# Contracting 64 rows instead of 128 in the first attention's score and maximum products, with heads paired across the halves of TensorE's array

## The chip, the core and the metric

The kernel runs on one core of a Trainium2 chip. The metric is the device time of one execution in microseconds (us); smaller is better. A core has five engines that run side by side and meet through semaphores: TensorE (PE; its loads of weights are shown as PEld), VectorE (DVE), ScalarE (ACT), GpSimd (POOL) and SyncE (SP), which issues the DMAs. TensorE writes to the 8 banks of the accumulation memory `ps` (128 partitions x 512 floats each), and VectorE and ScalarE read them from there.

## The reference

Two transformer layers with modulation: attention and a mixture of experts in each, for 1024 tokens of width 256. The change is in the attention of the first layer: 32 query heads of width 8 in 8 groups, where the 4 query heads of a group share a key head and a value head.

```
q = (X @ Wq).reshape(B, S, 32, 8).transpose(0, 2, 1, 3)
k = (X @ Wk).reshape(B, S, 8, 8).transpose(0, 2, 1, 3)
v = (X @ Wv).reshape(B, S, 8, 8).transpose(0, 2, 1, 3)
k = jnp.repeat(k, 4, axis=1)
v = jnp.repeat(v, 4, axis=1)
scores = jnp.einsum('bhqd,bhkd->bhqk', q, k) / np.sqrt(8)
weights = jax.nn.softmax(scores, axis=-1)
out = jnp.einsum('bhqk,bhkd->bhqd', weights, v)
return out.transpose(0, 2, 1, 3).reshape(B, S, 256) @ Wo
```

The softmax takes the maximum of each row off before the exponential.

## The kernel before, in words

The program is a row of stages, each a block in which every engine has its own list of instructions: load and turn the input, norm, first attention (`attention0_heads`, `attention0_output`), norm, experts, norm, second attention (`attention1`), norm, experts, store. The change is in `attention0_heads` alone.

That stage handles 16 units (`UNITS`): 8 groups of heads (g) times two halves of the queries (qh, 512 each). Queries and keys are split in a high and a low part. For each group, the queries of its four heads lie in one operand of 128 rows (`qa` and `qb`, L434 and L435), 32 rows (`QUAD`) to a head: 24 rows of parts of the head's 8 channels, and in `qb` two rows more that carry the negated row maximum. The keys `kk` (L393) have one slot of 128 rows per head, in which only that head's 32 rows are filled and the other 96 are zero. So one full product over 128 rows gives the scores of one head. GpSimd fills the four slots of a group (L839 to L841) from `krep`.

Each unit is worked through in two passes.

- *Maxima* (`max_blocks`, L597 to L610). For a tile of 128 queries (j), a head (h) and half of the keys, one product gives 128 queries x 512 keys in one bank. That is a block; a unit has 32 (`BLOCKS`). Blocks are made in groups of two and one in turn (`MAX_SIZE`), the groups of two into banks 4 and 5, those of one into bank 6; VectorE reduces a group with one instruction (`find_max`, L787). A group is not begun until the group two places earlier, which had the same banks, is reduced (`m_bank`). When a unit's blocks are done, `split_max` (L792 to L802) reduces the two halves of the keys, and writes the negated maximum as a high and a low part to `m4`. `spread_q_max` (L586) builds `qb` from that.
- *Scores* (`scores`, L612 to L620). For a tile of 128 keys (kt, 8 steps in a unit), a product for each head gives 128 keys x 512 queries in one bank. Two heads make a pair in banks 0 and 1 or 2 and 3; ScalarE takes the exponential of a pair with one instruction (L762), and the next pair may have these banks when that is done. The values products (`values`, L622 to L634) follow two steps later (`LAG`): four heads, each on 32 columns of the array, in plain 32-bit floats, all into bank 7.

TensorE's order is written out by hand (L663 to L682). In each step: at some steps first an extra (the turn of the last unit's outputs into a maximum bank at step 4, the keys of a coming group at step 1 of some units, `spread_q` at step 3, `spread_q_max` at step 6); then a group of maximum blocks, the scores of heads 0 and 1, a group, the scores of heads 2 and 3, any group that is left, and the values of two steps before. The maxima run 42 blocks ahead of the scores: those 42 (a unit and `LEAD`) are made in a lead ahead of the first step, beside the projections, and each step then adds four on average, in two or three groups. TensorE takes its list in order, so that a wait in it holds everything behind it.

Of the kernel before, what the change touches and what calls it, by code (L numbers as in the profile page):

```python
# [6 lines left out]
F32 = mybir.dt.float32  # L7
F32R = mybir.dt.float32r
BF16 = mybir.dt.bfloat16
ACT = mybir.ActivationFunctionType  # L10
# [404 lines left out]
def attention0_heads(nc, chip, att):  # L415
# [9 lines left out]
    SCALE = float(DH) ** -0.5  # L425
    BLOCKS = GQ * NJ
    SCORE_BANKS, MAX_BANKS, MAX_SIZE, PVB = (0, 2), (4, 6), (2, 1), 7
    QA_STEP, QB_STEP, TURN_STEP = 3, 6, 4
    with ExitStack() as ctx:
# [7 lines left out]
        ot = chip.sb("ac_ot", [P, 2, HALF], ctx=ctx)  # L437
        part = chip.sb("ac_mxp", [P, 2, 4 * GQ, NH], ctx=ctx)
        nm = chip.sb("ac_nm", [P, 2, 4, GQ], ctx=ctx)
# [8 lines left out]
        def group_of(u):  # L448
            return u // NH, u % NH

        JOBS = [(t, half) for t in (4, 0, 1, 2, 3) for half in range(NH)]
# [28 lines left out]
        for u in range(UNITS):  # L480
            for kt in range(STEPS):
                if kt == REP_STEP and u % NH == 0 and KREPS <= u // NH + 3 < KV_HEADS:
                    s_take(("rep", u // NH + 3))
                if kt == QA_STEP and u + 2 < UNITS:
                    s_take(("qa", u + 2))
                if kt == QB_STEP and u + 1 < UNITS:
                    s_take(("qb", u + 1))
                for h in range(0, GQ, 2):
                    s_take((u, kt, h))

# [30 lines left out]
        def exps_done(u, kt):  # L521

            return s_place[u, kt, GQ - 2][0] + 1

        @block.tensor
        def _(pe):
# [70 lines left out]
            def max_blocks(x):  # L597

                bank = m_bank(x)
                for i in range(m_place[x][1]):  # L600
                    u, p = divmod(x + i, BLOCKS)
                    g, qh = group_of(u)
                    j, h, half = p // (GQ * NH), p // NH % GQ, p % NH
                    if p == 0:
                        pe.wait_ge(score_free, s_place["qa", u][0] + 1)
                    if qh == 0 and j == 0 and half == 0:
                        pe.wait_ge(att.kk_done, g * GQ + h + 1)
                    last = nc.tensor.matmul(ps[:, bank + i, :], qa[:, u % 2, j * P:(j + 1) * P],  # L608
                                            kk[g % 2][:, h, half * HALF:(half + 1) * HALF], start=True, stop=True)
                last.then_inc(max_full, 1)  # L610

            def scores(u, kt, first):  # L612
                bank = s_bank((u, kt, first))
                if kt == 0 and first == 0:
                    pe.wait_ge(score_free, s_place["qb", u][0] + 1)
                for i in range(2):
                    last = nc.tensor.matmul(ps[:, bank + i, :],  # L617
                                            kk[group_of(u)[0] % 2][:, first + i, kt * P:(kt + 1) * P],
                                            qb[:, u % 2, :], start=True, stop=True)
                last.then_inc(score_full, 1)  # L620
# [42 lines left out]
            for u in range(UNITS):  # L663
                for kt in range(STEPS):
# [6 lines left out]
                    if kt == QB_STEP and u + 1 < UNITS:  # L671
                        spread_q_max(u + 1)
                    blocks = step_blocks[u, kt]
                    for x in blocks[0:1]:
                        max_blocks(x)
                    scores(u, kt, 0)
                    for x in blocks[1:2]:
                        max_blocks(x)
                    scores(u, kt, 2)
                    for x in blocks[2:]:  # L680
# [7 lines left out]
        def _(act):  # L688
# [58 lines left out]
            for u in range(UNITS):  # L747
                for kt in range(STEPS):
# [7 lines left out]
                    if step >= SLOTS:  # L756
                        act.wait_ge(pv_mm, step - SLOTS + 1)
                    for h in range(0, GQ, 2):
                        n, slot, _, _ = s_place[u, kt, h]
                        bank = SCORE_BANKS[slot]  # L760
                        act.wait_ge(score_full, n + 1)
                        nc.scalar.activation(probs[:, step % SLOTS, h:h + 2, :], ps[:, bank:bank + 2, :], ACT.Exp,  # L762
                                             scale=SCALE).then_inc(score_free, 1)
# [5 lines left out]
        def _(dve):  # L769
# [11 lines left out]
            def find_max(x):  # L781
                u, p = divmod(x, BLOCKS)
                n, size = m_place[x]
                bank = MAX_BANKS[n % 2]
                flat = part[:, u % 2].rearrange("p q s -> p (q s)")
                dve.wait_ge(max_full, n + 1)
# [5 lines left out]
            def split_max(u, found):  # L792

                dve.wait_ge(max_free, found)
                order.link(nc.vector.tensor_reduce(nm[:, u % 2].rearrange("p j h -> p (j h)"), part[:, u % 2], AX.X,
                                                   ALU.max, negate=True))
                if u >= 2:
                    dve.wait_ge(score_full, s_place["qb", u - 2][0] + 1)
                hi = m4q[:, u % 2, :, :, M_HI]
                order.link(nc.vector.tensor_copy(hi, nm[:, u % 2]))  # L800
                nc.vector.tensor_tensor(m4q[:, u % 2, :, :, M_LO], nm[:, u % 2], hi.bitcast(F32), ALU.subtract)\
                    .then_inc(m_ready, 1)  # L802
# [29 lines left out]
        def _(pool):  # L832
            pool.wait_ge(att.zeroed, 3)
            for g in range(KV_HEADS):
                pool.wait_ge(score_free, s_place["rep", g][0] + 1)
                if g >= 2:
                    pool.wait_ge(max_free, maxima_of((g - 1) * NH - 1))
                    pool.wait_ge(score_free, exps_done((g - 1) * NH - 1, STEPS - 1))
                for h in range(GQ):  # L839
                    rows = slice(h * QUAD, (h + 1) * QUAD)  # L840
# [1093 lines left out]
```

## Time and profile before

| | us |
|---|---|
| median of 3 runs | 1215.2 |
| their lowest and highest | 1211.83 and 1219.28 |
| profiled execution | 1224.3 |
| its span, from first to last instruction | 1222.5 |
| TensorE busy in the span | 1150.9 (94%) |
| VectorE busy | 821.6 (67%) |
| ScalarE busy | 621.7 (51%) |
| GpSimd busy | 213.9 (17%) |

The profile comes from one execution. The page has busy times, the span in 40 slices, and groups of instructions by line. Other views of the trace list the instructions in order of time or sum up stretches. In a row, `L608 PE MATMUL ps<-a_kk,ac_qa 128*128 128x512` is a product of line 608 that uses 128 rows and 128 columns of the array and writes 128 x 512 results from `kk` and `qa`. The time given for several instructions in order runs from the first one's start to the last one's end. A product's duration is longer than its distance from the next, since products overlap in the array. Text in brackets is the idle time before an instruction and what ended it.

### The profile page before, as it was taken

What the parts mean: (1) busy time and instruction counts of PE and PEld (TensorE: products, weight loads), DVE (VectorE), ACT (ScalarE), POOL (GpSimd) and SP (SyncE); (2) the same over time, 40 slices, a digit from 0 to 9 for tenths busy, and PEclk for the clock granted to TensorE, in tenths of its full rate; (3) what the DMA queues carried; (4) which work ended last, traced back from release to release, by engine and by line L of the source; (5) the groups of instructions that cost most, each with busy time, mean ns of one, the idle gap of its engine ahead of it and who ended that gap; (6) DMA issues with size and microseconds to landing.
All of it is one profiled execution on the core that took longest, in us unless ns stands there. A gap on an engine that the chain in (4) does not pass through costs nothing. (4 is left out here: it accounts for less than half of the span.)

```text
span 1222.5 us, 15288 instructions
## 1 busy us (share of the span) xinstructions
PE 1150.9 (94%) x5476; PEld 790.2 (65%) x5476; DVE 821.6 (67%) x1159; ACT 621.7 (51%) x856; POOL 213.9 (17%) x165
## 2 busy tenths in 40 slices
PE   7889999999999999888999999999999868999997
PEld 6554554455455544457888678887878746788885
DVE  7687777777777774455666666564737557677776
ACT  3346666666666667441222265454625325566663
POOL 4200101101010100041544200000000035444430
PEclk8889999999999999987999999999999998999999
DMA  3000000000000000023333000000000010754542
GB/s 131 0 1 1 1 1 1 1 1 1 1 1 1 1 1 1 27 79 109 111 119 107 17 14 19 0 17 0 4 0 1 1 47 27 193 153 137 145 121 69
DMA packets 27624, 50.73 MB, mean 41 GB/s; under 512 B 7184, under 2 KB 14096, under 8 KB 27568
## 3 DMA queue, kind: packets, MB, share of 16 engines
q1 hardware_dynamic: 27568, 49.99, 14.1%
q8 instruction: 34, 0.56, 0.2%
q14 instruction: 22, 0.18, 0.0%
HBM read 48.61 MB, written 1.38 MB: 41 GB/s over the span
## 5 line engine op out<-in xcount | busy, mean ns | idle before, releaser
L787 DVE TENSOR_REDUCE ac_mxp<-ps 128x2 f32<-128x1024 f32 (+1 forms) x337 | 316.5, 965 | 96.5 <-PE ps L608 96.5
L762 ACT ACTIVATE ac_p<-ps 128x1024 f32<-128x1024 f32 x256 | 248.5, 1022 | 111.7 <-PE ps L617 111.6
L608 PE MATMUL ps<-a_kk,ac_qa 128*128 128x512 f32 x512 | 191.4, 432 | 14.4 <-DVE ac_mxp L787 12.9
L617 PE MATMUL ps<-ac_qb,a_kk 128*128 128x512 f32 x512 | 161.9, 399 | 0.4 <-ACT ac_qb L692 0.2
L608 PEld LDWEIGHTS ps<-a_kk,ac_qa 128*128 128x128 f32 x512 | 89.6, 191 | 111.1 <-DVE ac_mxp L787 87.0
L1265 ACT ACTIVATE e_a<-ps 128x512 f32<-128x512 f32 x102 | 60.9, 598 | 159.6 <-PE ps L325 158.8
L631 PE MATMUL ps<-ac_p,a_vall 128*32 128x512 f32 x1024 | 136.0, 604 | 0.0
L1179 DVE TENSOR_TENSOR e_hl<-e_hf,e_hh 128x512 fp32r<-128x512 f32 x96 | 100.6, 1088 | 42.3 <-ACT e_hh L1284 41.6
L617 PEld LDWEIGHTS ps<-ac_qb,a_kk 128*128 128x128 f32 x512 | 95.0, 189 | 30.0 <-ACT ac_p L762 9.0
L325 PE MATMUL ps<-h_hi,e_wh 128*128 128x512 f32 x272 | 109.2, 401 | 0.0
L325 PE MATMUL ps<-h_lo,e_wh 128*128 128x512 f32 x272 | 108.5, 399 | 0.0
L325 PE MATMUL ps<-h_hi,e_wl 128*128 128x512 f32 x272 | 107.6, 396 | 0.0
L841 POOL CAST a_kk<-a_krep 32x1024 fp32r<-32x1024 f32 x32 | 33.1, 1035 | 353.8 <-ACT ac_p L762 328.6
L1101 POOL TENSOR_TENSOR e_wh<-e_raw,e_zero 128x512 fp32r<-128x512 f32 (+1 forms) x51 | 67.0, 1314 | 154.5 <-PE ps L1220 117.2
L1328 DVE TENSOR_TENSOR e_hf<-e_t,e_cwb 128x512 f32<-128x512 f32 x96 | 88.2, 947 | 7.3 <-ACT e_t L1271 6.9
L1102 POOL TENSOR_TENSOR e_wl<-e_raw,e_wh 128x512 fp32r<-128x512 f32 (+1 forms) x51 | 89.5, 1755 | 4.0
L1220 PE MATMUL ps<-e_hh,e_wh 128*128 128x512 f32 x204 | 81.8, 401 | 5.1 <-ACT e_hh L1284 5.1
L1220 PE MATMUL ps<-e_hh,e_wl 128*128 128x512 f32 x204 | 81.1, 397 | 0.0
L938 POOL CAST r_wh<-r_w 128x32 fp32r<-128x32 f32 (+1 forms) x2 | 0.5, 250 | 398.3 <-DMA r_w<-in_router 398.3
L1220 PE MATMUL ps<-e_hl,e_wh 128*128 128x512 f32 x204 | 64.7, 399 | 0.2 <-DVE e_hl L1179 0.2
L1284 ACT ACTIVATE e_hh<-e_hf 128x512 fp32r<-128x512 f32 x96 | 55.4, 621 | 15.2 <-DVE e_hf L1328 15.2
L325 PEld LDWEIGHTS ps<-h_hi,e_wh 128*128 128x128 f32 x272 | 52.1, 192 | 12.7
(265 smaller groups left out, 1820.8 us busy)
## 6 DMA issues: line engine op xcount, KB each, us to landing
e_cwb<-e_cwd SPq DMA_DIRECT2D x64, 256.0 KB, 3.9
e_raw<-in_experts SPq DMA_DIRECT2D x34, 256.0 KB, 2.6
e_cwb<-e_cwd SPq DMA_DIRECT2D x16, 512.0 KB
e_raw<-in_experts SPq DMA_DIRECT2D x17, 384.0 KB, 3.2
mo_w<-in_wmod SPq DMA_DIRECT2D x2, 1536.0 KB, 8.1
x_tok<-in_x SPq DMA_DIRECT2D x2, 512.0 KB, 4.6
out_x<-s_o SPq DMA_DIRECT2D x2, 512.0 KB, 3.2
ap_rk<-in_rep_k SPq DMA_DIRECT2D x1, 512.0 KB, 8.6
```

Source lines behind the costliest of these rows:

```text
L325: last = nc.tensor.matmul(pe_out, w(k), m(k), start=(i == 0), stop=(i == n - 1))
L608: last = nc.tensor.matmul(ps[:, bank + i, :], qa[:, u % 2, j * P:(j + 1) * P], kk[g % 2][:, h, half * HALF:(half + 1) * HALF], start=True, ...
L617: last = nc.tensor.matmul(ps[:, bank + i, :], kk[group_of(u)[0] % 2][:, first + i, kt * P:(kt + 1) * P], qb[:, u % 2, :], start=True, stop ...
L631: last = nc.tensor.matmul(ps[h * QUAD:(h + 1) * QUAD, PVB, :], vall[:, group_of(u)[0], kt, :], probs[:, step % SLOTS, h, :], start=(kt == ...
L762: nc.scalar.activation(probs[:, step % SLOTS, h:h + 2, :], ps[:, bank:bank + 2, :], ACT.Exp, scale=SCALE).then_inc(score_free, 1)
L787: nc.vector.tensor_reduce(flat[:, p:p + size], ps[:, bank:bank + size, :], AX.X, ALU.max)\
L1101: order.link(nc.gpsimd.tensor_tensor(w_hi[:], raw[:], self.zero[:].to_broadcast(list(raw.shape)), ALU.add))
L1102: nc.gpsimd.tensor_tensor(w_lo[:], raw[:], w_hi[:].bitcast(F32), ALU.subtract).then_inc(self.w_split, 1)
L1179: op(hl[:, pos % RINGS, :], source, hh[:, pos % RINGS, :].bitcast(F32), ALU.subtract).then_inc(hl_done, 1)
L1220: return nc.tensor.matmul(chip.ps[:, c * NH + half, :], w[slot][:, WUP + c * P:WUP + (c + 1) * P], h[:, ring, :], start=opens, stop=closes ...
L1265: nc.scalar.activation(a[:, half, :], chip.ps[:, bank, :], ACT.Silu if gated else ACT.Relu)\
L1328: nc.vector.tensor_tensor(hf[:, ring, :], t[:, pos % S, half, :], cwb[:, slot, half, :], ALU.mult)\
```

## The change

The score and the maximum products use 64 rows of their operands rather than 128. Rows 0 to 63 hold heads 0 and 1 of a group, rows 64 to 127 heads 2 and 3; of the 64 rows that a product takes, 32 are still the zeros of the other head's place. Rows 64 to 127 lie on the other half of the array's rows (its "tile" in the code). A pair is now a head of the first half and one of the second (heads 0 and 2, then 1 and 3, `head_of`), and the order of the maximum blocks has the half as its innermost index, so that neighbouring blocks are on different halves. TensorE notes on which half the last maximum block before a pair of scores lies, and starts the pair with the other half. The exponentials write to every second head (`pair::2`), `split_max` reads and writes its small tiles in the new order, and GpSimd fills the heads' slots in the order 0, 2, 1, 3. The number of products, their columns and their banks, and the order of the steps stay.

```diff
-    BLOCKS = GQ * NJ
+    BLOCKS, BLOCKS_Q = GQ * NJ, GQ * NH
...
-        part = chip.sb("ac_mxp", [P, 2, 4 * GQ, NH], ctx=ctx)
+        part = chip.sb("ac_mxp", [P, 2, BLOCKS], ctx=ctx)
...
+        def head_of(pair, tile):
+
+            return pair + 2 * tile
+
+        def tile_rows(tile):
+
+            return slice(tile * 2 * QUAD, (tile + 1) * 2 * QUAD)
...
-                for h in range(0, GQ, 2):
-                    s_take((u, kt, h))
+                for pair in range(2):
+                    s_take((u, kt, pair))
...
-                    j, h, half = p // (GQ * NH), p // NH % GQ, p % NH
+                    j, pair, half, tile = p // BLOCKS_Q, p // (2 * NH) % 2, p // 2 % NH, p % 2
+                    h, rows = head_of(pair, tile), tile_rows(tile)
...
-                        pe.wait_ge(att.kk_done, g * GQ + h + 1)
-                    last = nc.tensor.matmul(ps[:, bank + i, :], qa[:, u % 2, j * P:(j + 1) * P],
-                                            kk[g % 2][:, h, half * HALF:(half + 1) * HALF], start=True, stop=True)
+                        pe.wait_ge(att.kk_done, g * GQ + 2 * pair + tile + 1)
+                    last = nc.tensor.matmul(ps[:, bank + i, :], qa[rows, u % 2, j * P:(j + 1) * P],
+                                            kk[g % 2][rows, h, half * HALF:(half + 1) * HALF], start=True, stop=True)
...
-            def scores(u, kt, first):
-                bank = s_bank((u, kt, first))
-                if kt == 0 and first == 0:
+            def scores(u, kt, pair, first):
+
+                bank = s_bank((u, kt, pair))
+                if kt == 0 and pair == 0:
                     pe.wait_ge(score_free, s_place["qb", u][0] + 1)
-                for i in range(2):
-                    last = nc.tensor.matmul(ps[:, bank + i, :],
-                                            kk[group_of(u)[0] % 2][:, first + i, kt * P:(kt + 1) * P],
-                                            qb[:, u % 2, :], start=True, stop=True)
+                for tile in (first, 1 - first):
+                    rows = tile_rows(tile)
+                    last = nc.tensor.matmul(ps[:, bank + tile, :],
+                                            kk[group_of(u)[0] % 2][rows, head_of(pair, tile), kt * P:(kt + 1) * P],
+                                            qb[rows, u % 2, :], start=True, stop=True)
...
+                    tile = 1
                     for x in blocks[0:1]:
                         max_blocks(x)
-                    scores(u, kt, 0)
+                        tile = (x + m_place[x][1] - 1) % 2
+                    scores(u, kt, 0, 1 - tile)
                     for x in blocks[1:2]:
                         max_blocks(x)
-                    scores(u, kt, 2)
+                        tile = (x + m_place[x][1] - 1) % 2
+                    scores(u, kt, 1, 1 - tile)
...
-                        nc.scalar.activation(probs[:, step % SLOTS, h:h + 2, :], ps[:, bank:bank + 2, :], ACT.Exp,
+                        nc.scalar.activation(probs[:, step % SLOTS, pair::2, :], ps[:, bank:bank + 2, :], ACT.Exp,
...
-                order.link(nc.vector.tensor_reduce(nm[:, u % 2].rearrange("p j h -> p (j h)"), part[:, u % 2], AX.X,
+                halves = part[:, u % 2].rearrange("p (x n t) -> p x t n", n=NH, t=2)
+                order.link(nc.vector.tensor_reduce(nm[:, u % 2].rearrange("p j (h t) -> p (j h) t", t=2), halves, AX.X,
                                                    ALU.max, negate=True))
...
-                for h in range(GQ):
+                for h in (0, 2, 1, 3):
```

## Rows read from the trace of the kernel before

**Rows 1.** The page: busy time of the engines, and TensorE's granted clock by slice.
```profile
PE 1150.9 (94%) x5476; PEld 790.2 (65%) x5476; DVE 821.6 (67%) x1159; ACT 621.7 (51%) x856; POOL 213.9 (17%) x165
...
PEclk8889999999999999987999999999999998999999
```

**Rows 2.** Groups of instructions: busy us, mean ns; idle us before, and releasers.
```profile
L787 DVE TENSOR_REDUCE ac_mxp<-ps 128x2 f32<-128x1024 f32 (+1 forms) x337 | 316.5, 965 | 96.5 <-PE ps L608 96.5
L762 ACT ACTIVATE ac_p<-ps 128x1024 f32<-128x1024 f32 x256 | 248.5, 1022 | 111.7 <-PE ps L617 111.6
L608 PE MATMUL ps<-a_kk,ac_qa 128*128 128x512 f32 x512 | 191.4, 432 | 14.4 <-DVE ac_mxp L787 12.9
...
L631 PE MATMUL ps<-ac_p,a_vall 128*32 128x512 f32 x1024 | 136.0, 604 | 0.0
```

**Rows 3.** Windows: us, busy (count) of PE, PEld, DVE, ACT, POOL; granted clock, DMA.
```profile
327.99:354.99 27.00, 26.52 (x139) 13.56 (x140) 20.74 (x26) 17.27 (x21) 4.14 (x4) 1.00 0.00 1
...
476.60:503.00 26.40, 25.09 (x144) 8.71 (x142) 0.90 (x4) 20.85 (x23) 0.00 (x0) 1.00 0.00 1
```

**Rows 4.** Timeline of one unit: start us, duration us, instruction, idle before it.
```profile
326.86 1.07 PE L631 MATMUL ps<-ac_p,a_vall 128*32 128x512 f32 x8
...
333.84 1.06 PE L631 MATMUL ps<-ac_p,a_vall 128*32 128x512 f32 x8
...
335.82 0.29 DVE L811 TENSOR_TENSOR a_out<-ps,ac_ri 128x128 f32<-128x128 f32 x1
...
336.27 0.40 PE L608 MATMUL ps<-a_kk,ac_qa 128*128 128x512 f32 x1
...
341.77 0.50 PE L590 MATMUL ps<-a_qT,a_repq_r 128*128 128x512 f32 x1
...
347.32 1.07 PE L631 MATMUL ps<-ac_p,a_vall 128*32 128x512 f32 x8
348.32 0.30 PEld L608 LDWEIGHTS ps<-a_kk,ac_qa 128*128 128x128 f32 x2 [0.84 <-DVE ac_mxp L787]
348.32 0.73 PE L608 MATMUL ps<-a_kk,ac_qa 128*128 128x512 f32 x2
...
349.09 1.82 DVE L787 TENSOR_REDUCE ac_mxp<-ps 128x2 f32<-128x1024 f32 x2 [0.53 <-PE ps L608]
...
350.37 0.73 PE L608 MATMUL ps<-a_kk,ac_qa 128*128 128x512 f32 x2 [0.16 <-DVE ac_mxp L787]
...
351.03 1.07 PE L631 MATMUL ps<-ac_p,a_vall 128*32 128x512 f32 x8
351.14 1.22 DVE L787 TENSOR_REDUCE ac_mxp<-ps 128x2 f32<-128x1024 f32 x1 [0.23 <-PE ps L608]
352.03 0.19 PEld L608 LDWEIGHTS ps<-a_kk,ac_qa 128*128 128x128 f32 x1 [0.84 <-issue]
352.03 0.50 PE L608 MATMUL ps<-a_kk,ac_qa 128*128 128x512 f32 x1
...
352.37 0.63 PE L617 MATMUL ps<-ac_qb,a_kk 128*128 128x512 f32 x2
352.57 0.69 DVE L787 TENSOR_REDUCE ac_mxp<-ps 128x1 f32<-128x512 f32 x1 [0.20 <-PE ps L608]
...
353.85 1.06 PE L631 MATMUL ps<-ac_p,a_vall 128*32 128x512 f32 x8
```

**Rows 5.** Timeline: values products at the stage's end, and whole-array products of plain floats.
```profile
498.43 2.78 PE L631 MATMUL ps<-ac_p,a_vall 128*32 128x512 f32 x24
...
514.95 3.60 PE L80 MATMUL ps<-xT,ident 128*128 128x512 f32 x8
```

**Rows 6.** Windows of 2 us in the lead; two score products soon after (timeline).
```profile
70.00:72.00 2.00, 1.02 (x3) 0.48 (x3) 2.00 (x4) 0.00 (x0) 0.00 (x0) 1.00 0.00 0
...
74.00:76.00 2.00, 2.00 (x9) 1.70 (x7) 1.82 (x2) 0.31 (x1) 0.00 (x0) 0.50 0.00 0
...
76.44 1.19 PE L617 MATMUL ps<-ac_qb,a_kk 128*128 128x512 f32 x2
```

More of the change, by code:

```diff
@@ L521, in exps_done @@
         def exps_done(u, kt):
-            return s_place[u, kt, GQ - 2][0] + 1
+            return s_place[u, kt, 1][0] + 1
         @block.tensor
@@ L757, in _ @@
                         act.wait_ge(pv_mm, step - SLOTS + 1)
-                    for h in range(0, GQ, 2):
-                        n, slot, _, _ = s_place[u, kt, h]
+                    for pair in range(2):
+                        n, slot, _, _ = s_place[u, kt, pair]
                         bank = SCORE_BANKS[slot]
                         act.wait_ge(score_full, n + 1)
-                        nc.scalar.activation(probs[:, step % SLOTS, h:h + 2, :], ps[:, bank:bank + 2, :], ACT.Exp,
+                        nc.scalar.activation(probs[:, step % SLOTS, pair::2, :], ps[:, bank:bank + 2, :], ACT.Exp,
                                              scale=SCALE).then_inc(score_free, 1)
@@ L784, in find_max @@
                 bank = MAX_BANKS[n % 2]
-                flat = part[:, u % 2].rearrange("p q s -> p (q s)")
+                flat = part[:, u % 2]
                 dve.wait_ge(max_full, n + 1)
@@ L798, in split_max @@
                     dve.wait_ge(score_full, s_place["qb", u - 2][0] + 1)
-                hi = m4q[:, u % 2, :, :, M_HI]
-                order.link(nc.vector.tensor_copy(hi, nm[:, u % 2]))
-                nc.vector.tensor_tensor(m4q[:, u % 2, :, :, M_LO], nm[:, u % 2], hi.bitcast(F32), ALU.subtract)\
+                by_pair = m4q[:, u % 2].rearrange("p q (t h) r -> p q h t r", t=2)
+                negated = nm[:, u % 2].rearrange("p j (h t) -> p j h t", t=2)
+                hi = by_pair[:, :, :, :, M_HI]
+                order.link(nc.vector.tensor_copy(hi, negated))
+                nc.vector.tensor_tensor(by_pair[:, :, :, :, M_LO], negated, hi.bitcast(F32), ALU.subtract)\
                     .then_inc(m_ready, 1)
```

## The prediction

> **What bounds the kernel now.** I read the page's first two parts, then the groups of instructions, then windows over the stage that the diff touches, then that stage step by step in order of time.
>
> TensorE is busy for 1150.9 us of the 1222.5 us span, and its granted clock is at or near full in almost every slice [rows 1]. A busy figure of that kind can't say what a change in one stage is worth, so the stage comes next. The first attention's four dear groups are the row maxima on VectorE (L787, 337 reductions), the exponentials on ScalarE (L762, 256), the 512 maximum products (L608) with, from the same scheme, 512 score products (L617), and the values products (L631) [rows 2]. VectorE sat idle for 96.5 us before the maxima, always for a product of L608; ScalarE for 111.7 us before the exponentials, for a product of L617. So both wait for TensorE. One unit of the stage (eight steps) is 27.00 us long, with TensorE busy for 26.52, VectorE for 20.74 and ScalarE for 17.27 [rows 3]. TensorE therefore sets the pace, VectorE is next at 77%, ScalarE third at 64%. In the last stretch, where no maxima are left, ScalarE is busy for 20.85 of 26.40 us.
>
> Inside a unit I take the start of the values products of a step as the mark: nine marks from 326.86 to 353.85 bound eight steps [rows 4]. Their lengths in order are 3.04, 3.94, 3.22, 3.71, 3.50, 3.05, 3.71, 2.82 us. The steps differ by how many groups of maximum blocks they hold (a group is two blocks or one, in turn), and each kind can be rebuilt from rows 4:
> - From a mark to the next product: 1.00 (351.03 to 352.03). From that first product to the next: 0.34 (352.03 to 352.37). In a stream one product follows another by 0.23 (two take 0.63, and the 0.40 of one alone leaves 0.23). From the last product to the next mark: 0.32.
> - Two groups, one block and two: 1.00 + 0.34 + 5 x 0.23 + 0.32 = 2.81; the trace has 2.82. TensorE's stream alone.
> - Groups of one, two, one: 1.00 + 0.34 + 6 x 0.23 + 0.32 = 3.04; the trace has 3.05. Again the stream.
> - Groups of two, one, two: the last group needs the bank of the first, so it waits until VectorE has reduced that. 1.00 + 0.77 (348.32 to the reduction at 349.09) + 1.22 (a two-block reduction) + 0.06 (release; product at 350.37) + 0.66 (that group to the mark at 351.03) = 3.71, as in the trace. Here TensorE waits for VectorE with every later instruction queued behind the wait.
>
> **The change, part by part.** *The products.* Counts stay: 512 and 512, same columns, same weight loads. Only the rows halve, and neighbours lie on different halves. No row of this trace has two products on two halves of the rows, so the cost is bounded. The nearest row is the values products: four heads, each on its own 32 columns of the array, in two halves each, 24 of them in 2.78 us; a full-array product of the same kind takes 3.60 / 8 = 0.45 each, so eight take 1.00 rather than 3.6 [rows 5]. There parts of the array do run side by side. By that row two half-array products side by side take one slot of 0.23, that is 0.115 each. Loads of weights don't forbid it: two loads take 0.30 where one takes 0.19, so they follow each other by 0.11 [rows 4]. Lower bound 0.115; upper bound 0.23 if they don't overlap; beyond it 0.40 (each waits for the end of the one before). I take 0.115, nearest to the values row.
>
> The Trainium skill, "TensorEngine Tiling (Array Packing)", Theoretical Speedup, gives up to a factor of two for a contraction of 64 rows. By that factor alone each step would shed 4 x 0.23 = 0.92 us, 118 us over 128 steps. The same page of the Trainium skill, PSUM Bottleneck, says that packing speeds up the array but not the emptying of its banks. The trace is with this second rule: a reduction takes 1.22 or 0.69 however its products came [rows 4], and VectorE's 20.74 us a unit stay.
>
> *What that gives, by kind of step.* I rebuild the same steps with the second product of a pair 0.11 behind the first and a pair in one 0.23 slot.
> - Two, one, two: the group is full 0.12 earlier (0.65 for 0.77), and the last group to the mark falls from 0.66 to 0.54. 3.47, a gain of 0.24. There are three in a unit; one also holds the products that spread q, and the array changes its shape once more between them and the group, some 0.1 (0.32 against 0.23 is what a change of shape costs at the mark today). 3 x 0.24 - 0.1 = 0.62.
> - One, two, one: the stream would now be 2.4, so the last block meets the wait: 1.00 + 0.54 (352.03 to its reduction at 352.57) + 0.69 + 0.06 + 0.42 (0.32, and 0.10 because a product after a wait takes 0.50, not 0.40) = 2.71. Gain 0.34; two in a unit: 0.68.
> - One, two, plain: the two-block group needs the bank of the last step's final group. That one was released 0.54 before the mark, is reduced from 0.11 to 1.33 after it, and so the new group starts at 1.39; four products in 0.34, then 0.32: 2.05. Gain 0.77.
> - The step with the turned outputs (from the mark at 333.84, 3.22 long): its one-block group waits until VectorE has left the output bank at 336.11, and starts at 336.27, 2.43 after the mark, in both kernels. The three products and the switch behind it shrink from 0.79 to 0.55. Gain 0.24.
> - The step that spreads q with the maxima (3.50): mark to 341.77 is 1.00, five products and a switch 0.83, then seven products in 0.74 (with 0.1 for a bank that ScalarE empties), 0.32: 2.89. Gain 0.61.
>
> Sum for a unit: 0.62 + 0.68 + 0.77 + 0.24 + 0.61 = 2.9 us, 27.0 to 24.1. VectorE needs 20.74 of it, so it is late next, mostly in the waits above. 512 blocks less the 42 done ahead leave 470, four in a step: 117 steps, 14.7 units; 14.7 x 2.9 = 43 us. In the last stretch ScalarE idles for 26.40 - 20.85 = 5.5 us [rows 3]; the shorter fill takes about half of it, 2.6. In the lead, where VectorE's reductions already end the waits, a pair filled 0.12 earlier is worth about 1. Together 47 us.
>
> *The other edits* I take at nothing. The strided view of the maxima's last reduction keeps its 128x32 elements; its three short VectorE instructions would cost three times 0.2 again if they doubled, and lie a step ahead of the products that need them. The exponentials write alternate heads in whole rows of 512, as long as before; ScalarE's idle time, 24.1 - 17.27 = 6.8 us of a unit, would cover a fifth more (3.3 us). GpSimd's order of heads (L841) changes, not its four copies, which end several steps before their first use. No DMA is touched.
>
> The sum is made against the profiled execution's 1224.3 us, so 1177; that execution is 9.1 above the median of the runs, 1215.2, which gives **1168 us** for the time.
>
> **Rivals.**
> 1. *The halves don't overlap* (the change doesn't do what it says). 0.23 per product stays, and three or four changes of shape a unit at 0.1 come on top: about 5 us, 1220. For it: no row shows row halves side by side. Against: the values row shows it for columns.
> 2. *Each product waits for the one before.* Going from one half to the other would empty the array: 0.40 in place of 0.23, in a stream of eight 8 x 0.17 = 1.4 us a step, about 1215 + 128 x 1.4 = 1390. It makes the kernel slower from any spacing above 0.23. Against it: values products change columns at every instruction and follow each other by 0.116.
> 3. *The clock falls.* After a stretch with only three products in 2 us the granted clock went to 0.50 (1.2 GHz), and two products took 1.19, not 0.63 [rows 6]. With products packed in pairs the array stands idle for longer in each step. At that level a step's values and pairs are 2.0 + 4 x 0.46 + about 0.6 = 4.4, against 3.0 forecast and 3.4 now: the gain of 47 is gone from 34 such steps on, and all 128 would give 1350. Against it: pairs and values still fill about 1.8 of 3.0 us, and the last stretch, where products already wait in each step, keeps a granted 1.00 [rows 3].
> 4. *VectorE alone sets the pace.* If the waits overlap better than I rebuilt, a unit comes to 20.74 plus little, say 22: 14.7 x 5 = 74, so 1141; the floor is 14.7 x 6.26 = 92, so 1123. Against it: the wait in the two-one-two steps holds everything behind it. The Trainium skill's factor of two (Theoretical Speedup, above), taken whole, would be this rival and more, 1215 - 118 = 1097, and that lies under the floor.
>
> **How the numbers follow.** Forecast 0.72 (its own range 1145 to 1192: each kind of step off by a third); rival 1 0.10, rival 2 0.05, rival 3 0.07, half of it near 1230 and half beyond, rival 4 0.06. The range 1133 to 1212 holds nearly all of the forecast and of rival 4 and a little of rivals 1 and 3, 0.8 together. Faster by over 1% (what a measurement of this kernel can tell from no change): forecast and rival 4, and a part of rivals 1 and 3 where the overlap or the clock is only partly lost, 0.81. Within 1%: most of rival 1, 0.08. Slower: rival 2, most of rival 3 and a little of rival 1, 0.11.
>
> **What would show it.** Right: the same L608 and L617 counts with pairs starting about 0.1 apart; a unit of about 24 us; TensorE waiting for VectorE in the one-two-one steps too; VectorE's share of a unit near 86%; the granted clock 1.00 throughout the steps. The steps told wrong: pairs 0.23 apart (rival 1), 0.40 apart (rival 2), a granted 0.50 within the steps (rival 3), or a wait before the two-one-two groups that is no longer 1.2 us long (rival 4). A unit still near 27 us with pairs 0.1 apart would mean that the waits swallowed the whole gain.

## The result, and the profile after

| | before | after |
|---|---|---|
| median of 4 runs, us | 1217.24 | 1171.95 |
| lowest and highest, us | 1211.83 and 1220.4 | 1168.7 and 1175.7 |
| profiled execution, us | 1224.3 | 1173.2 |
| its span, us | 1222.5 | 1171.4 |

The ratio is 0.9633, with an interval of 0.9585 to 0.9682: faster, by 45.3 us. The forecast was 1168, faster by 47.

The page after, its busy line and the granted clock by slice, which answer to [rows 1]:

```profile
PE 1075.8 (92%) x5476; PEld 715.8 (61%) x5476; DVE 816.9 (70%) x1159; ACT 618.6 (53%) x856; POOL 213.4 (18%) x165
...
PEclk8879999999999999989999999999999998999999
```

The counts are those of before, so no instruction went. TensorE's busy time fell by 75 us, the span by 51: busy time isn't time on the path. The groups of instructions after, in the columns of [rows 2]:

```profile
L801 DVE TENSOR_REDUCE ac_mxp<-ps 128x2 f32<-128x1024 f32 (+1 forms) x337 | 311.0, 963 | 56.4 <-PE ps L617 56.3
L776 ACT ACTIVATE ac_p<-ps 128x1024 f32<-128x1024 f32 x256 | 248.0, 1024 | 69.7 <-PE ps L628 66.4
L617 PE MATMUL ps<-a_kk,ac_qa 64*128 64x512 f32 x512 | 163.9, 477 | 35.6 <-DVE ac_mxp L801 31.0 <-POOL a_kk L858 1.6
...
L628 PE MATMUL ps<-ac_qb,a_kk 64*128 64x512 f32 x512 | 136.8, 437 | 3.2 <-ACT ac_p L776 1.6 <-ACT a_krep L728 1.3 <-ACT ac_qb L706 0.3
```

Lines have moved: L608, L617, L631, L762, L787 and L698 (the copy of a unit's outputs) of before are L617, L628, L642, L776, L801 and L712 here. `64*128` says that the products now take 64 rows. One product is no shorter (477 ns against 432); what changed is how they overlap, which a mean duration doesn't show. The waits have changed sides: VectorE's idle time for products fell from 96.5 to 56.3 us, ScalarE's from 111.6 to 66.4, while TensorE's for reductions rose from 12.9 to 31.0. TensorE's stream no longer sets the pace alone.

Two windows, one unit and the last stretch, in the columns of [rows 3]:

```profile
326.22:349.91 23.69, 21.68 (x140) 8.91 (x138) 20.35 (x27) 17.10 (x20) 0.00 (x0) 1.00 0.00 1
...
434.00:457.90 23.90, 20.79 (x140) 6.13 (x140) 1.10 (x4) 19.28 (x22) 0.00 (x0) 1.00 0.00 1
```

A unit takes 23.69 us where it took 27.00. VectorE's work in it is nearly the same (20.35 against 20.74), so VectorE is busy for 86% of it rather than 77%. The granted clock is 1.00 in both windows.

Where the 45 us came from can be read off the copies of the units' outputs, one per unit. The timeline after has the first of them and the last but two:

```profile
108.00 0.60 ACT L712 ACTIVATE ac_ot<-ps 128x512 f32<-128x512 f32 x1
...
420.94 0.60 ACT L712 ACTIVATE ac_ot<-ps 128x512 f32<-128x512 f32 x1
```

Before, the same two copies start at 108.87 and 462.96. Up to the first one (the lead and the first ten steps) the change gained 0.9 us; in the 13 units between the two, 354.1 - 312.9 = 41.2, or 3.17 a unit; from there to the last one (501.28 before, 455.74 after) 3.5. That makes 45.6. The 3.5 has two parts: up to the start of the last maximum product (9.82 us behind the copy before, 8.41 after) 1.4, and in the stretch without maxima 2.1. The rest of the 51 between the two profiled executions lies behind the stage, in code that did not change: the profiled execution of before was some 7 above its median, the one of after 1.3.

The steps of a unit, again from one start of the values products to the next, against before [rows 4] and the forecast (us; the groups of maximum blocks in a step are 1-2-1, 2-1-2 or 1-2):

| step | before | forecast | after |
|---|---|---|---|
| 1-2-1 | 3.04 | 2.70 | 2.70 |
| 2-1-2 with the spread of q | 3.94 | 3.8 | 3.68 |
| with the turned outputs | 3.22 | 2.98 | 2.98 |
| 2-1-2 | 3.71 | 3.47 | 3.25 |
| with the spread for the scores | 3.50 | 2.89 | 3.01 |
| 1-2-1 | 3.05 | 2.71 | 2.70 |
| 2-1-2 | 3.71 | 3.47 | 3.25 |
| 1-2 | 2.82 | 2.05 | 2.12 |
| unit | 27.0 | 24.1 | 23.7 |

Four of the 13 units between the two copies also make the keys of a coming group (L575 before, L583 after) in their 1-2 step. Such a step took 3.60 before and takes 3.36, a gain of 0.24 and not of 0.70; that is why the mean unit gained 3.17 and the one in the table 3.30.

The timeline after, of the second plain 2-1-2 step and the 1-2 step behind it:

```profile
343.01 1.06 PE L642 MATMUL ps<-ac_p,a_vall 128*32 128x512 f32 x8
...
344.00 0.51 PE L617 MATMUL ps<-a_kk,ac_qa 64*128 64x512 f32 x2
...
344.35 0.63 PE L628 MATMUL ps<-ac_qb,a_kk 64*128 64x512 f32 x3
...
344.55 3.04 DVE L801 TENSOR_REDUCE ac_mxp<-ps 128x2 f32<-128x1024 f32 x3 [0.29 <-PE ps L617]
...
345.83 0.50 PE L617 MATMUL ps<-a_kk,ac_qa 64*128 64x512 f32 x2 [0.63 <-DVE ac_mxp L801]
...
346.26 1.06 PE L642 MATMUL ps<-ac_p,a_vall 128*32 128x512 f32 x8
...
348.38 1.06 PE L642 MATMUL ps<-ac_p,a_vall 128*32 128x512 f32 x8
```

A pair of products is done in 0.51 us, where one alone took 0.50 and two took 0.73 [rows 4]. VectorE starts 0.55 after the first product (344.00 to 344.55), where it was 0.77. The wait of the last group for VectorE (345.83, in brackets) is still there, and behind it only 0.43 to the mark. So the step is 1.00 + 0.55 + 1.22 + 0.06 + 0.43 = 3.26.

### The profile page after: what moved, and what is told of

It is laid out like the page before. It is cut to its first block and busy times, and to the rows that moved or that the text cites. A ratio compares the mean times of both kernels' runs of the same rounds, so it can differ in the third digit from the quotient of the medians.

```text
span 1171.4 us, 15288 instructions
## 1 busy us (share of the span) xinstructions
PE 1075.8 (92%) x5476; PEld 715.8 (61%) x5476; DVE 816.9 (70%) x1159; ACT 618.6 (53%) x856; POOL 213.4 (18%) x165
## 5 line engine op out<-in xcount | busy, mean ns | idle before, releaser
L801 DVE TENSOR_REDUCE ac_mxp<-ps 128x2 f32<-128x1024 f32 (+1 forms) x337 | 311.0, 963 | 56.4 <-PE ps L617 56.3
L776 ACT ACTIVATE ac_p<-ps 128x1024 f32<-128x1024 f32 x256 | 248.0, 1024 | 69.7 <-PE ps L628 66.4
L617 PE MATMUL ps<-a_kk,ac_qa 64*128 64x512 f32 x512 | 163.9, 477 | 35.6 <-DVE ac_mxp L801 31.0
L617 PEld LDWEIGHTS ps<-a_kk,ac_qa 64*128 64x128 f32 x512 | 68.8, 188 | 150.0 <-DVE ac_mxp L801 120.1
L628 PE MATMUL ps<-ac_qb,a_kk 64*128 64x512 f32 x512 | 136.8, 437 | 3.2 <-ACT ac_p L776 1.6
L642 PE MATMUL ps<-ac_p,a_vall 128*32 128x512 f32 x1024 | 136.8, 608 | 0.1
L325 PE MATMUL ps<-h_lo,e_wh 128*128 128x512 f32 x272 | 108.9, 400 | 0.0
L628 PEld LDWEIGHTS ps<-ac_qb,a_kk 64*128 64x128 f32 x512 | 63.2, 188 | 25.6 <-ACT ac_p L776 12.9
L1694 DVE SCALAR_TENSOR_TENSOR b_al<-ps,b_b,b_ah 128x512 fp32r<-128x512 f32 x16 | 12.0, 751 | 69.6 <-ACT b_ah L1639 69.6
```

Of the source, the lines that this page charges most:

```text
L325: last = nc.tensor.matmul(pe_out, w(k), m(k), start=(i == 0), stop=(i == n - 1))
L617: last = nc.tensor.matmul(ps[:, bank + i, :], qa[rows, u % 2, j * P:(j + 1) * P], kk[g % 2][rows, h, half * HALF:(half + 1) * HALF], start ...
L628: last = nc.tensor.matmul(ps[:, bank + tile, :], kk[group_of(u)[0] % 2][rows, head_of(pair, tile), kt * P:(kt + 1) * P], qb[rows, u % 2, : ...
L642: last = nc.tensor.matmul(ps[h * QUAD:(h + 1) * QUAD, PVB, :], vall[:, group_of(u)[0], kt, :], probs[:, step % SLOTS, h, :], start=(kt == ...
L776: nc.scalar.activation(probs[:, step % SLOTS, pair::2, :], ps[:, bank:bank + 2, :], ACT.Exp, scale=SCALE).then_inc(score_free, 1)
L801: nc.vector.tensor_reduce(flat[:, p:p + size], ps[:, bank:bank + size, :], AX.X, ALU.max)\
```

## The experiments

Two theories stood at the start. *Overlap*: two products on different halves run side by side, the fill of a pair costs the slot of one, and a unit is shorter by that until VectorE's reductions hold it. *Rows or order*: something else in the change (fewer rows, the new order of blocks and heads) does it. All kernels below, with two columns taken from each one's trace: the start of the first copy of a unit's outputs, and the time from that to the last, 15 units later. The ratio is to the kernel before, run on the same chip.

| kernel | median, us | ratio, interval | first copy | to the last |
|---|---|---|---|---|
| before | 1217.24 | | 108.9 | 392.4 |
| after | 1171.95 | 0.9633, 0.9585 to 0.9682 | 108.0 | 347.7 |
| e1 | 1219.39 | 1.0018, 0.9993 to 1.0042 | 106.1 | 392.4 |
| e2 | 1241.06 | 1.0168, 1.0087 to 1.0249 | 127.6 | 398.5 |
| e3 | 1261.69 | 1.0352, 1.0288 to 1.0416 | 121.8 | 424.1 |
| e4 | 1226.66 | 1.0089, 1.0062 to 1.0116 | 108.4 | 402.7 |
| e5 | 1130.78 | 0.9289, 0.9254 to 0.9324 | 95.5 | 318.6 |
| e6 | 1187.99 | 0.9752, 0.9714 to 0.9789 | 97.2 | 375.0 |
| e7 | 1165.03 | 0.9563, 0.9516 to 0.9609 | 107.0 | 342.2 |
| e8 | 1229.46 | 1.0093, 1.0059 to 1.0127 | 108.8 | 404.5 |
| e9 | 1171.70 | 0.9622, 0.9594 to 0.9650 | 108.0 | 347.7 |
| e10 | 1168.76 | 0.9608, 0.9585 to 0.9630 | 106.8 | 347.6 |
| e11 | 1166.75 | 0.9586, 0.9555 to 0.9616 | 106.8 | 344.4 |
| e12 | 1166.35 | 0.9598, 0.9562 to 0.9635 | 106.3 | 342.1 |

**e1 and e2: order alone, rows alone.** e1 is the changed kernel with all 128 rows in each product:

```diff
         def tile_rows(tile):
-            return slice(tile * 2 * QUAD, (tile + 1) * 2 * QUAD)
+            return slice(0, P)
```

> The changed kernel with its new order of heads and blocks, but every score and maximum product over all 128 rows again. If the gain comes from products on the two halves running side by side: the kernel before's time, 1217 us within 5, products 0.23 us apart, a unit of 27.0 us. If the new order (heads 0 and 2 paired, blocks with the half innermost, strided exponentials) brings it: 1172.

e2 takes 64 rows, but always the same ones, so that no two neighbours lie on different halves:

```diff
-            return slice(tile * 2 * QUAD, (tile + 1) * 2 * QUAD)
+            return slice(0, 2 * QUAD)
```

> Every score and maximum product takes 64 rows, but all of them rows 0 to 63, so that no two neighbours lie on different halves; the products of heads 2 and 3 then meet only zeros (their scores and maxima are left out). If side by side is the cause: products stay 0.23 us apart, a unit of 27.0 us, 1217 us within 5. If a product over 64 rows is by itself the cheaper one: 1172. If a step from one half to the other had a price, this one would be under 1172.

e1 gives the time of before, with the same 392.4 us from copy to copy: the new order, the interleaved writes of the exponentials and the strided view are worth nothing either way. e2, timeline, two pairs of neighbours:

```profile
333.21 0.73 PE L617 MATMUL ps<-a_kk,ac_qa 64*128 64x512 f32 x2
...
333.78 0.61 PE L628 MATMUL ps<-ac_qb,a_kk 64*128 64x512 f32 x2
```

Two products of 64 rows on one half take 0.73, exactly as two of 128 rows did [rows 4]; on two halves they take 0.51. Half the rows are worth nothing by themselves. Only the overlap is left, and the theory of rows or order falls.

That e2 comes out slower than before was not foreseen. Copy to copy it lost 6 us, 0.4 a unit: its plain steps are as long as before (3.03, 3.70 and 2.80), and the three with other products over all 128 rows are longer by 0.14 to 0.18 (spread of q 4.12, turned outputs 3.40, spread for the scores 3.64). The other 18.7 lie ahead of the first copy. A window there:

```profile
84.00:112.00 28.00, 27.96 (x77) 15.39 (x79) 15.41 (x20) 12.88 (x13) 0.00 (x0) 0.50 0.00 0
```

TensorE is busy throughout, and yet stays at the lower of its two levels (0.50, 1.2 GHz) for all 28 us. Before, the granted clock was back at 1.00 by 80 to 82. The Trainium skill, "TensorE: Matmul & The Clock Gate", Part 1, has the clock follow how busy TensorE has been. By that rule the clock would be at 1.00 soon after 84. The window differs from it, and the measurement decides.

**e3 and e4: one kind of product alone.** e3 gives the scores all rows, so that only the maximum products are paired; e4 gives the maximum products all rows, so that only the scores are. The first edit below is e3, the second e4.

```diff
                 for tile in (first, 1 - first):
-                    rows = tile_rows(tile)
+                    rows = slice(0, P)
```

```diff
-                    h, rows = head_of(pair, tile), tile_rows(tile)
+                    h, rows = head_of(pair, tile), slice(0, P)
```

> Maximum products on halves as in the changed kernel, score products over 128 rows. A step then changes the array's shape between each group and each pair of scores, three or four times more than in the changed kernel. If a change of shape costs some 0.1 us, as forecast: what four half-price products save (0.46 us a step) is given back but for 0.1, so 1200 to 1217 us, with 0.3 us or more between the last maximum product and the first score product. If a change of shape is free: three 0.46 us gains in the two-one-two steps and 0.3 in the others, some 2.9 us a unit, 1175 to 1185.

> Score products on halves, maximum products over 128 rows; as many changes of shape as with maxima only. If a change costs some 0.1 us: 1205 to 1225 us, nearly no gain. If it is free: the two-one-two steps gain nothing, since their wait for VectorE stays as long (0.77 to fill, 0.66 behind), the other steps up to 0.35, so 1.7 us a unit, about 1192.

Both came out slower than before, e3 by 3.5% and e4 by 0.9%, and both missed their expectations (e4 by 2 us). e3, timeline of TensorE over a 1-2-1 step:

```profile
329.18 1.07 PE L642 MATMUL ps<-ac_p,a_vall 128*32 128x512 f32 x8
...
330.18 0.50 PE L617 MATMUL ps<-a_kk,ac_qa 64*128 64x512 f32 x1
330.61 0.73 PE L628 MATMUL ps<-ac_qb,a_kk 128*128 128x512 f32 x2
331.27 0.50 PE L617 MATMUL ps<-a_kk,ac_qa 64*128 64x512 f32 x2
...
332.78 1.07 PE L642 MATMUL ps<-ac_p,a_vall 128*32 128x512 f32 x8
```

From a product of 64 rows to the next of 128 it is 0.43 (330.18 to 330.61), where one follows another by 0.23 in a stream of one shape: a change of the array's shape costs 0.20. The prediction had put it at 0.1, from the 0.32 ahead of a mark, 0.09 over a slot; the 0.34 behind the first product after the values [rows 4] is another 0.11 over a slot, and the two together are the 0.20.

A 1-2-1 step of e3 has four changes more than before (between each group and each pair of scores) and saves one slot, since only its group of two is a pair: 4 x 0.20 - 0.23 = 0.57. It takes 3.60 (329.18 to 332.78), against 3.05. A 2-1-2 step saves two slots, so that its stream, 1.00 + 0.34 + 7 x 0.23 + 0.32 = 3.27 before, comes to 3.61; it takes 3.60 to 3.62, a little less than the 3.71 of before, since it no longer waits for VectorE. A 1-2 step, with three changes and one pair, takes 3.16 against 2.82. Copy to copy that makes 31.7 / 15 = 2.1 a unit. The other 13 us of e3 lie ahead of the first copy, at the lower clock again (0.50 until about 102).

e4 has as many changes and saves two slots in each step, one for each pair of scores: 4 x 0.20 - 0.46 = 0.34, and its 1-2-1 steps take 3.37, against 3.05. Its 2-1-2 steps take 3.71, as before:

```profile
354.39 1.06 PE L642 MATMUL ps<-ac_p,a_vall 128*32 128x512 f32 x8
...
355.39 0.73 PE L617 MATMUL ps<-a_kk,ac_qa 128*128 128x512 f32 x2
...
356.16 1.82 DVE L801 TENSOR_REDUCE ac_mxp<-ps 128x2 f32<-128x1024 f32 x2 [0.69 <-PE ps L617]
...
357.44 0.73 PE L617 MATMUL ps<-a_kk,ac_qa 128*128 128x512 f32 x2
358.10 1.07 PE L642 MATMUL ps<-ac_p,a_vall 128*32 128x512 f32 x8
```

The group is full after 0.77, its reduction takes 1.22, and the last group follows as it did before [rows 4]: the changes of shape lie beside that wait. So e4 lost only 10.3 / 15 = 0.7 a unit.

The Trainium skill, "TensorEngine Tiling (Array Packing)", Key Properties, says that changing the tiling mode drains the array and changing only the tile within a mode does not. Here the trace agrees: 0.43 across shapes, and a pair on two halves within 0.51. It gives no price, and the price is what decides this case: the change pays because both kinds of product go to 64 rows together. Either half of it alone is a loss.

**e5 and e6: is VectorE the next bound?** In e5 the reductions read 256 of the 512 keys of each block (the other half of the maxima is left out; all products stay); e6 does the same to the kernel before.

```diff
-                nc.vector.tensor_reduce(flat[:, p:p + size], ps[:, bank:bank + size, :], AX.X, ALU.max)\
+                nc.vector.tensor_reduce(flat[:, p:p + size], ps[:, bank:bank + size, 0:HALF // 2], AX.X, ALU.max)\
```

> The changed kernel, with each of VectorE's maximum reductions over 256 of the 512 columns of a block (the other half of the keys is left out of the maxima), so that a reduction costs about half and VectorE is far from its bound. If the rest of a step is mostly waiting for VectorE: the two-one-two steps lose the wait of 0.6 us or more (3.25 to about 2.5), the one-two-one steps 0.3, a unit falls from 23.7 to about 20 us, 1172 to about 1120. If TensorE's own list holds the step: no more than 10 us less.

> The same halved reductions in the kernel before (half of the keys left out of the maxima). Only its two-one-two steps wait for VectorE (3.71 us; their stream alone would be 1.00 + 0.34 + 7 x 0.23 + 0.32 = 3.27): three of them a unit, 1.3 us, so 1217 to about 1198. If VectorE held the kernel before as well: 1170 or less.

Windows of one unit of e5:

```profile
294.48:316.03 21.55, 21.30 (x140) 8.90 (x138) 12.30 (x27) 17.09 (x20) 0.00 (x0) 1.00 0.00 1
```

With VectorE's work down from 20.35 to 12.30 the unit falls from 23.69 to 21.55, and TensorE is busy for all but 0.25 of it. So at least 2.1 us of a unit are waits for VectorE. The same edit on before takes a unit from 27.00 to 25.70 only. Copy to copy the two are worth 29.1 and 17.4 us: shorter reductions are worth 1.7 times as much after the change, as they should be when VectorE is nearer the bound. Both also gained some 12 us ahead of the first copy that I had not counted. The lead's reductions are on its path, but the granted clock differs too: it was low there from 75 to 89 in after and from 72 to 79 in before, only between 70 and 74 in e5, and never between 60 and 130 in e6. How the 12 us divide between the two is not shown. e5 still missed its expectation by 11 us, since I had the unit at 20 with the 2-1-2 wait gone: such a step takes 2.71 there, not 2.5, for its last group still starts 0.05 after the first one's reduction, which now takes 0.69.

**e7 and e8: take the wait off the values products.** The values products need no maxima. Put ahead of the last group, they would fill TensorE's wait for VectorE.

```diff
+                    values(u * STEPS + kt - LAG)
                     for x in blocks[2:]:
                         max_blocks(x)
-                    values(u * STEPS + kt - LAG)
```

> The changed kernel with the values products moved ahead of a step's third group, so that they fill the time in which TensorE waits for VectorE to release that group's bank. If the wait with the values queued behind it is what is late next: two-one-two steps from 3.25 to about 2.7 us, a unit from 23.7 to about 21.5, held by VectorE's 20.4; 1172 to about 1140. If VectorE then starves for groups while the values run (they take 1.00 us): no change, 1165 to 1180.

> The same move in the kernel before. There only the two-one-two steps wait, and TensorE's list is 26.5 of 27.0 us of a unit by its busy time, 3.27 of 3.71 in such a step by its stream: at most 3 x 0.44 us a unit, 1217 to about 1200. If the move is worth as much here as in the changed kernel, the gain has nothing to do with the halves.

On the changed kernel it gained 5.5 us from copy to copy, 7 in the median, with an interval that touches that of after; the 1140 of the first theory was missed. On before it lost 0.9%. The timeline of e8 shows why:

```profile
385.46 0.97 PE L608 MATMUL ps<-a_kk,ac_qa 128*128 128x512 f32 x3
...
386.23 1.82 DVE L787 TENSOR_REDUCE ac_mxp<-ps 128x2 f32<-128x1024 f32 x2 [0.98 <-PE ps L608]
...
387.51 0.73 PE L608 MATMUL ps<-a_kk,ac_qa 128*128 128x512 f32 x2 [0.62 <-DVE ac_mxp L787]
...
388.64 1.06 PE L631 MATMUL ps<-ac_p,a_vall 128*32 128x512 f32 x8
```

VectorE sits idle for 0.98 us while the values run and no block is ready for it; then two groups come at once, and TensorE waits 0.62 at 387.51, one group further on. The wait moved, and didn't go. In e7 the same place has VectorE idle for 0.52 (until 340.31) and TensorE waiting for 0.85 (until 341.59).

**e11: even steps.** The maximum banks are used one block at a time, three banks in turn, in place of groups of two and one in two places; four blocks a step, two ahead of the first scores and one ahead of the second (the places of the lead's jobs were scaled with the count of groups).

```diff
-    SCORE_BANKS, MAX_BANKS, MAX_SIZE, PVB = (0, 2), (4, 6), (2, 1), 7
+    SCORE_BANKS, MAX_BANKS, PVB = (0, 2), (4, 5, 6), 7
...
-                if n >= 2:
-                    pe.wait_ge(max_free, n - 1)
-                return MAX_BANKS[n % 2]
+                if n >= 3:
+                    pe.wait_ge(max_free, n - 2)
+                return MAX_BANKS[n % 3]
```

> The changed kernel with the maximum blocks in groups of one, in three banks by turns, rather than two and one in two places; a step holds two blocks, a pair of scores, one, a pair, one, then the values. VectorE's work is the same (0.6 us a block, back to back), but a bank comes free after 0.6 us and three are in turn. If the coarse groups are what TensorE waits for: a unit falls from 23.7 to 21 to 21.5 us, near VectorE's 20.4, and 1172 to 1130 to 1145. If VectorE starves while the values run whatever the groups are: above 1160.

```profile
341.76 1.06 PE L642 MATMUL ps<-ac_p,a_vall 128*32 128x512 f32 x8
...
342.75 0.50 PE L617 MATMUL ps<-a_kk,ac_qa 64*128 64x512 f32 x2
...
343.29 2.48 DVE L801 TENSOR_REDUCE ac_mxp<-ps 128x1 f32<-128x512 f32 x4 [0.21 <-PE ps L617]
...
344.03 0.49 PE L617 MATMUL ps<-a_kk,ac_qa 64*128 64x512 f32 x1
...
344.45 1.06 PE L642 MATMUL ps<-ac_p,a_vall 128*32 128x512 f32 x8
```

The timeline above is one plain step, of 2.69 (341.76 to 344.45), and the others are within 0.02 of it: four reductions, 2.48 in all, and 0.21 of idle time. The 3.25 of the 2-1-2 steps is gone, but so is the 2.12 of the 1-2 step, the step with the spread for the scores went from 3.01 to 3.53, and a unit is 23.50 where it was 23.69. The 21 to 21.5 that I had hoped for needs VectorE to do less, not to be fed more evenly.

**e9, e10 and e12: the start half, and the lead.** e9 starts each pair of scores on a fixed half. e10 gives the lead's products all 128 rows. e12 is e7 with all rows in the lead and the first four steps. The edits in this order:

```diff
-                    scores(u, kt, 0, 1 - tile)
+                    scores(u, kt, 0, 0)
...
-                    scores(u, kt, 1, 1 - tile)
+                    scores(u, kt, 1, 0)
```

```diff
-                    h, rows = head_of(pair, tile), tile_rows(tile)
+                    h, rows = head_of(pair, tile), slice(0, P) if lead else tile_rows(tile)
...
-                max_blocks(x)
+                max_blocks(x, True)
```

```diff
-            return slice(tile * 2 * QUAD, (tile + 1) * 2 * QUAD)
+            return slice(tile * 2 * QUAD, (tile + 1) * 2 * QUAD) if tile_rows.halves else slice(0, P)
...
+            tile_rows.halves = False
...
+                    tile_rows.halves = u * STEPS + kt >= 4
```

> The changed kernel, but every pair of scores starts with the first half, whatever half the last maximum block lies on. If products on one half must follow each other by 0.23 us: of the 16 pairs of scores in a unit some half now start on the half just used, and each such place costs 0.1 where TensorE's stream holds the step: 0 to 0.8 us a unit, 1172 to 1184. If the order within a pair does not matter: 1172 within 3.

> The changed kernel with the 42 lead blocks over all 128 rows, the steps on halves. In the changed kernel the granted clock was 0.50 from 75 to 89 us, in the kernel before from 72 to 79. If products over half of the rows are what keeps the clock down in and after the lead: the granted clock is back at 1.00 by about 80, the second values products come 2 to 3 us earlier, 1172 to about 1168. If the clock falls only because TensorE waits for VectorE in the lead: low from 72 to 89 again, 1172 to 1175.

> The kernel with the values ahead of the third group (1165), with all 128 rows in the lead blocks and in the first four steps, halves from the fifth step on. If half rows keep the granted clock down after the lead: it is back at 1.00 by about 80 us as in the kernel before (with half rows at 89), and the fifth values products come 3 us earlier than in the values-first kernel's 97.29; about 1161. If the clock does not care for the rows: low to 86 or later, 1165 or more, since the four steps cost 0.5 us each.

e9 has the time of after to 0.3 us: noting the last half buys nothing that can be measured. Windows around the first steps, with the granted clock third from the end, the first fence of after, the second of e7, the third of e12, the fourth of e10, the fifth of e5:

```profile
86.00:88.00 2.00, 2.00 (x7) 0.79 (x5) 0.00 (x0) 0.47 (x1) 0.00 (x0) 0.50 0.00 0
...
90.00:92.00 2.00, 2.00 (x17) 0.79 (x15) 1.80 (x3) 0.62 (x1) 0.00 (x0) 1.00 0.00 0
```

```profile
76.00:80.00 4.00, 3.94 (x16) 2.49 (x15) 2.74 (x5) 2.09 (x3) 0.00 (x0) 0.50 0.00 0
80.00:84.00 4.00, 3.76 (x14) 1.91 (x12) 3.42 (x4) 3.15 (x4) 0.00 (x0) 0.50 0.00 0
```

```profile
76.00:80.00 4.00, 4.00 (x13) 2.27 (x13) 3.03 (x4) 2.54 (x3) 0.00 (x0) 0.83 0.00 0
80.00:84.00 4.00, 3.35 (x16) 2.07 (x19) 3.54 (x5) 3.15 (x4) 0.00 (x0) 1.00 0.00 0
```

```profile
84.00:86.00 2.00, 2.00 (x9) 0.29 (x1) 0.77 (x2) 0.40 (x1) 0.00 (x0) 0.50 0.00 0
```

```profile
74.00:76.00 2.00, 1.79 (x12) 0.65 (x15) 1.49 (x4) 2.00 (x3) 0.00 (x0) 1.00 0.00 0
```

After is still at 0.50 in the window from 86; e7 in that from 80, where e12 is at 1.00 with 3.35 us of busy TensorE against 3.76. So with all rows in the first steps the clock came back earlier, but that bought nothing: from the products that spread the first maxima to the fifth values products e12 takes 21.39 us (75.25 to 96.64) and e7 21.35 (75.94 to 97.29). I take it that the full-row steps cost what the clock gave; no run separates the two. The 3 us that were expected did not come, and the median is no lower (1166.35 against 1165.03).

e10 stays at 0.50 until about 87, with all 128 rows in its lead, as its second theory had it: the lead's rows alone are not what keeps the clock down. Whether it is the rows of the first steps stays open, because the clock differs between traces for other reasons as well. e5 has half rows throughout, fell at about 70 and is back at 1.00 by 74; e1 and e4, with 128 rows in the maximum products, show no fall at all between 60 and 130, though before, with the same rows as e1, does. e10 is 3 us under after, and within the interval of after. e7, e11 and e12 are the fastest here of those that reduce all keys, and can't be told apart.

## Why the prediction was right

**What set the pace.** TensorE's stream with VectorE next, read from one unit [rows 3]: right. e5 and e6 show the place of VectorE from both sides, and a unit after is 23.69 with VectorE at 86%, close to the forecast (24.1, 86%).

**The overlap.** Taken as 0.115 a product from a row of column tiles [rows 5], since no row had two halves of the rows. Right in kind, and e1 and e2 show that it is the whole cause: rivals 1 and 2 fall, as products on one half stay 0.23 apart and those on two halves don't wait for each other.

**The terms of the sum.** One was too small and most of the others too large, and they nearly cancel. The mechanism held; that the total came within 2 us of the measured 45.3 is luck.
- The plain 2-1-2 step gained 0.46, not 0.24. The prediction's "second product of a pair 0.11 behind the first" was the step that was off: the pair fills as fast as one product, so that the fill is 0.55 rather than 0.65 and the last group to the mark 0.43 rather than 0.54. The 2-1-2 step with the spread of q gained 0.26, not 0.14. That is 0.56 a unit more than forecast.
- The 1-2-1 and the turn step came out as rebuilt in total; the 1-2 step gained 0.70, not 0.77.
- The change of shape was taken at 0.1 and is 0.20 (e3). In the changed kernel it stands in the two steps with a spread: the one for the scores took 3.01, not 2.89.
- The keys of a coming group have no term. The prediction counted 14.7 units like the one it rebuilt; in four of them the 1-2 step holds these products and gained 0.24, not the 0.77 of the sum, about 2 us less in all. Even so the 13 units between the copies gained 41.2, where 13 x 2.9 = 37.7 was forecast.
- The stretch without maxima gained 2.1 (forecast 2.6).
- The lead. The forecast had it gain 1, and the first unit its 2.9. The first copy came only 0.9 earlier. The products that spread the first maxima start 1.3 later than before (76.03 against 74.71), and the first four steps, to the mark at 89.97, take 13.9, against 13.5 before (to 88.21): they gained nothing. e10, with all rows in the lead, starts its own at 74.88, so halves gained nothing in the lead either that these traces show. The lower clock, which rival 3 had priced for whole steps, lasted there until about 89 in place of 79 to 80, and from 90 to the end of the stage it is at 1.00: rival 3 was true in the first four steps and nowhere else. The size is rough, since the clock ahead of the first copy differs from trace to trace: e1, with the same rows as before, never fell between 60 and 130 and has that copy at 106.1, where before has it at 108.9.

**What was taken at nothing.** The interleaved exponentials, the strided view and GpSimd's order: e1 holds all of them and has the time of before.

**Rival 4** (VectorE alone sets the pace, 1141) stayed out, and the reason given holds in part: the wait in the 2-1-2 steps still holds what is behind it. But e11 took that wait away and got a fifth of a microsecond a unit, so it is not the only reason; there VectorE is idle for 0.21 in each plain step, before the first block behind the values.

## What to carry to other kernels

Operands padded with zeros cost nothing in rows, but they stop two products from running side by side: if half of the rows can be dropped, put neighbours on different halves, and move every product of the stream to the same shape at once, since each change of shape costs nearly the slot of a product. Before packing, rebuild a step of each kind from one timeline and find the engine that ends its wait; the gain stops there (3.2 of 27 us here, where the slots of the products alone, 8 x 0.92, would have given 7.4). A later reordering that fills a wait is worth trying only after asking who starves while the filler runs: the same edit gained 5.5 us from copy to copy on one of these kernels and lost 12.1 on the other.

## What was not expected of the hardware

- A pair of 512-column products on the two halves of the rows is done in 0.50 to 0.51 us, the time of one alone; on one half it takes 0.73.
- Going between products of 64 and 128 rows costs 0.20 us each time, about as much as a product's slot of 0.23.
- With every score and maximum product on one half of the rows (e2), TensorE stayed at the lower clock from 82 to about 115, though it was busy for 27.96 of the 28.00 us from 84 to 112. In the other traces the lower clock lasted, at this place, from not at all (e1, e4, e6) through 3 us (e5) and 14 (after) to 26 (e3), and neither the rows of the lead (e10) nor half rows as such (e5) decide it. What the chip goes by stays open.
